# Unread TensorE products in two waits of a linear-attention pipeline step

### What does this kernel compute?

```python
def _phi(x, rf, m):
    norms_sq = jnp.sum(x * x, axis=-1, keepdims=True)
    proj = jnp.einsum('bhtd,md->bhtm', x, rf)
    scale = jnp.exp(-norms_sq * 0.5) / math.sqrt(m)
    return jnp.concatenate([jnp.cos(proj), jnp.sin(proj)], axis=-1) * scale
...
Qf, Kf = _phi(Q, rf, m), _phi(K, rf, m)
KV = jnp.einsum('bhnd,bhnv->bhdv', Kf, V)
QKV = jnp.einsum('bhnd,bhdv->bhnv', Qf, KV)
K_sum = jnp.sum(Kf, axis=2)
Z = jnp.maximum(jnp.einsum('bhnd,bhd->bhn', Qf, K_sum)[..., None], 1e-06)
out = (QKV / Z).transpose(0, 2, 1, 3).reshape(B, T, D) @ wo.T
...
x = x + _L0_attn_a_ref(_layernorm(x), ...)
x = x + _L0_ffn_ref(_layernorm(x), ...)      # top 2 of 8 experts
x = x + _L0_attn_b_ref(_layernorm(x), ...)   # the block above
x = x + _L0_ffn_ref(_layernorm(x), ...)
```

### What does the change do?

In each step that has both `feat` and `tail` (seven of the eight steps with `feat`), five unread products of 128x128 by 128x512 in bf16 go into `H_A` ahead of the wait for the features of unit 1. The wait that `H_A` has been read stands before them now. In each step with `head` and `feat` (seven), three unread products go into `F[:, 0]` ahead of the wait for the transposed rows, behind a wait that unit 2's angles have been read out of it; unit 0 had that same wait already, and keeps it.

```diff
                     if past >= 0:
                         pe.wait_ge(S["rank_read"], past + 1)
+                    pe.wait_ge(S["qkv_used"], b.k(3, 4))
+                    if tail:
+                        for _ in range(5):
+                            mm(H_A[:, :], identb[:, :], w1k[:, :], start=True, stop=True)
                     pe.wait_ge(S["feat"], b.k(1, 4))
-                    pe.wait_ge(S["qkv_used"], b.k(3, 4))
                     for a in range(2):
...
                 if head:
                     if not feat:
                         keep_clock(2)
+                    if feat:
+                        pe.wait_ge(S["ang"], b.k(2, 4))
+                        keep_clock(3)
                     pe.wait_ge(S["axt"], h.n())
                     unit(h, 0, not feat)
```

### What did one profiled run look like?

The page is one execution under the profiler, slowest core; times in us unless marked ns, Lnnn a source line. Parts: engine busy times, 40 slices in busy tenths (PEclk is TensorE's granted clock), DMA queues, the critical chain, the costliest instruction groups (busy, mean ns, idle before and its releaser), DMA issues.

```text
span 695.9 us, 11338 instructions
## 1 busy us (share of the span) xinstructions
PE 539.5 (78%) x3728; PEld 393.1 (56%) x3728; DVE 451.9 (65%) x1665; ACT 362.4 (52%) x590; POOL 396.4 (57%) x503
## 2 busy tenths in 40 slices
PE   1769888885189999964689889988973389999940
PEld 1426554452069999962456656665641179999930
DVE  7778999854525454533788999998965234545516
ACT  2447666642026545521888888788742045455510
POOL 5223777876667777662221255665547657777640
PEclk9979999997599999996999999999996599999985
DMA  6994001111123433334201221220001124333319
GB/s 197 417 427 190 33 33 34 34 41 35 47 54 115 133 113 114 107 93 84 30 3 29 32 49 21 59 47 25 28 26 49 46 62 141 108 114 102 99 55 343
DMA packets 33727, 65.54 MB, mean 94 GB/s; under 512 B 7688, under 2 KB 17168, under 8 KB 31632
## 3 DMA queue, kind: packets, MB, share of 16 engines
q0 software_dynamic: 13024, 29.41, 15.2%
q1 hardware_dynamic: 20656, 35.55, 14.4%
HBM read 28.45 MB, written 36.49 MB: 93 GB/s over the span
## 4 chain that ended last, share of the span: by engine, by line
PE 27%; DVE 8%; ACT 6%; POOL 5%; issue 4%; DMA 3%; SPq 0%; POOLq 0%; DVEq 0%
PE TB L1501 8%; POOL xs_dram L487 3%; PE TA L1743 3%; PE F L1667 2%; PE F L1494 2%; PE F L1492 2%; PE F L1493 2%; PE TA L1688 2%; PE TB L1688 1%; PE TA L1487 1%; DVE pair L1293 1%; POOL pair L555 1%; ACT L736 1%; ACT features L738 1%; ACT features L736 1%
## 5 line engine op out<-in xcount | busy, mean ns | idle before, releaser
L545 POOL DMA_INDIRECT y_dram<-pair,scatter_idx x128 | 124.7, 974 | 57.0 <-issue 40.5
L1501 PE MATMUL TB<-ew,hid 128*128 128x128 f32 x1024 | 119.6, 276 | 0.0
L1501 PEld LDWEIGHTS TB<-ew,hid 128*128 128x128 f32 x1024 | 116.9, 192 | 0.3 <-ACT hid L704 0.3
L704 ACT ACTIVATE hid<-F 128x1024 f32<-128x1024 f32 x64 | 65.6, 1026 | 84.8 <-PE F L1494 84.5
L846 DVE CAST xt_part<-TA 128x512 fp32r<-128x512 f32 x32 | 22.1, 692 | 101.8 <-PE TA L1487 101.8
L487 POOL DMA_INDIRECT xs_dram<-features,slot_idx x64 | 66.1, 1033 | 22.4 <-issue 22.4
L487 POOL DMA_INDIRECT xs_dram<-row_buf,slot_idx x64 | 64.6, 1009 | 22.5 <-issue 19.6
L1539 PE MATMUL F<-w1k,identb 128*128 128x512 bf16 x209 | 59.0, 423 | 17.7 <-DVE var_x L1274 15.0
L1492 PE MATMUL F<-xt_part,ew_part 128*128 128x512 f32 x128 | 53.0, 414 | 3.0 <-DVE xt_part L847 3.0
L1494 PE MATMUL F<-xt_part,ew_part 128*128 128x512 f32 x128 | 50.4, 394 | 0.0
L1493 PE MATMUL F<-xt_part,ew_part 128*128 128x512 f32 x128 | 49.8, 389 | 0.0
(11 more groups left out here) (322 smaller groups left out, 1276.8 us busy)
## 6 DMA issues: line engine op xcount, KB each, us to landing
xs_dram<-features SPq DMA_DIRECT2D x16, 1056.0 KB, 24.2
ew<-in_L_ffn_W SPq DMA_DIRECT2D x32, 256.0 KB
features<-y_dram SPq DMA_DIRECT2D x16, 256.0 KB, 5.5
x_all<-y_dram POOLq DMA_DIRECT2D x14, 256.0 KB, 5.0
x_all<-in_L_attn_a_x SPq DMA_DIRECT2D x8, 256.0 KB, 5.7
y_dram<-pair,scatter_idx POOLq DMA_INDIRECT x128, 2.2
out_dram<-x_all SPq DMA_DIRECT2D x8, 256.0 KB, 5.9
xs_dram<-features,slot_idx POOLq DMA_INDIRECT x64, 2.3
```

Source lines behind the costliest of these rows:

```text
L545: g.indirect_dma_start(y_dram[:, :], bass.IndirectOffsetOnAxis(scatter_idx[s][:, t:t + 1], 0), expert_out[s][:, t, :], None).then_inc(scat ...
L704: a(hid[s][:, 2 * half:2 * half + 2, :], F[:, 2 * half:2 * half + 2, :], ACT.Gelu).then_inc(eh_ready, 1)
L1501: ins = mm(dst[:, t * P:(t + 1) * P], hidden(c, t), w(c), start=(t == 0 and c == 0 and not onto), stop=(t == GT - 1 and c == 3))
```

### How fast was the old version?

| | |
|---|---|
| time, median of 3 | 696.83 us (696.58 to 703.19) |
| profiled execution, its own time | 697.61 us |
| its span | 695.9 us |
| TensorE, matmul | 539.5 us, 78% of the span |
| VectorE | 451.9 us, 65% |
| ScalarE | 362.4 us, 52% |
| GpSimd | 396.4 us, 57% |
| mean granted TensorE clock | 0.919 of full speed |

### What did the forecast say?

No single engine was taken to bound the attention pipeline: a step of about 22.6 us runs through VectorE, ScalarE and TensorE in turn. The sum was 696.8 - 1.4 (dip gone) + 0.3 (second place) = 695.7 us, range 693.6 to 698.6 us.

### What happened to the run time?

Run time stayed within half a per cent, down by 0.35%.

| | before | after |
|---|---|---|
| time, median | 699.50 us (20 runs, 695.41 to 703.90) | 697.39 us (20 runs, 695.11 to 699.72) |
| ratio | | 0.9965, 95% interval 0.9948 to 0.9982 |
| profiled execution, own time and span | 697.61 us, 695.9 us | 696.71 us, 695.0 us |
| mean granted clock in that execution, share of full speed | 0.919 | 0.919 |

The change makes the kernel 0.35% faster by the ratio, about 2.4 us; the two medians differ by 2.1 us. The three times known ahead had a median of 696.83 us; with 20 it is 699.50 us. The largest time falls by 4.2 us and the smallest by 0.3 us, and 9 of the 20 times before are above 700 us but none after: it is mostly the slower executions that change.

A forecast was written before the change was run, and what follows sets the result against it.

The forecast's parts named there:

- The new products fit in the holes and cost almost nothing: TensorE's two attention waits: five products take about 1.07 us of 1.41 to 1.46, three 0.64 of 0.69; nearly nothing on chain.
- the second place: TensorE's 0.69 us wait before unit 0, where three products just fit; 0.05 us a step allowed, 0.3 us in all.
- What they can bring is the clock: TensorE in the attention: the added products remove no work; the possible gain is the clock, 1.4 us if the dip goes.
- The dip costs 1.4 us: Attention steps: the clock dip's disappearance was entered in the sum as minus 1.4 us.
- One dip: Attention steps: the sum takes off a single dip, 1.4 us, from 696.8 us.
- Half-clock fillers make it slower: Both TensorE holes: fillers at half clock take 2.13 and 1.28 us, giving 705.8 us; slower by over 1% had chance 0.03.
- If a dip only moves to another stage, the time is unchanged: Whole kernel: a clock dip that leaves the attention steps but reappears in another stage brings no gain.

### Why was the prediction right, and which term was too small?

The main cause: before the change, TensorE's granted clock fell to half (0.50 from 477.10 to 480.40 us in the trace before) during one or more sets of key-value products (the 64 products of one step) behind a hole of about 1.45 us, and with five wide unread products in that hole no set was slow any more. Wide is 128x128 by 128x512. Seven sets of the stage get them; the first of the seven follows a longer hole (1.95 to 2.20 us without wide products) and was never slow. The runs side by side:

| kernel | traces | slow sets | ratio to before | times over 700 us |
|---|---|---|---|---|
| before | 2 | 1 and 2 of 7 | 1, 1.0014 | 50 of 107 |
| the change | 2 | 0 and 0 | 0.9965, 0.9954 | 0 of 32 |
| five wide products only | 1 | 0 | 0.9967 | 0 of 12 |
| three wide products only | 1 | 3 | 0.9996 | 6 of 12 |
| all eight, 8 columns wide | 2 | 3 and 0 | 0.9979, 0.9979 | 4 of 23 |
| all eight, 8x8 | 1 | 4 | 0.9988 | 4 of 12 |

A slow set takes 5.2 to 5.4 us at a granted clock of about 0.69 (0.68 to 0.70 over each of the 13), which is part half and part full: three microseconds inside each had 0.50 to 0.54, and the end of the set that was slow in the trace before had 1.00. A clean one takes 3.66 us at 1.00. With the wide five in place no set of 21 was slow, without them 13 of 42 were. In 87 executions of the kernel before with a recorded clock, the 50 at a mean clock of 0.912 or less took 3.3 us longer than the rest (the mean also holds dips of other stages, in the trace before 0.66 from 160 to 200 us and 0.74 from 508 to 560 us). No run of the change or of the five products alone was below 0.915.

The holes ahead of the slow sets are 1.20 to 1.63 us long, and the same hole is followed now by a slow set and now by a clean one: 1.46 us stood ahead of both the slow set at 477.24 us and the clean one at 430.95 us in the trace before.

Point by point:

- "The new products fit in the holes and cost almost nothing": right. Five products took 1.24 us by the timeline in a wait that left 0.34 us over. Unit 0 (the first products for the next group's feature angles) began 4.93 us after the key-value products, against 4.94 us before, and five steps without a slow set took 114.64 us with the new products and 114.67 us without. The 0.3 us that was set aside for the second place wasn't needed: in the step shown above, ScalarE's copy of the rows, on which unit 0 waits, ended 0.05 us ahead of unit 0 (389.67 and 389.72 us), and the three products had ended by then. The forecast took the first hole as 1.41 to 1.46 us everywhere; in the first of the seven steps it was 2.13 us, which changed nothing.
- "What they can bring is the clock": right. The five wide products alone gave a ratio of 0.9967 and no slow set. With 8x8 products in the same places four sets were slow again and the ratio was 0.9988 (0.9959 to 1.0017), so instructions in these places don't prevent slow sets by being there: five 8x8 products (0.27 us together) left four of seven sets slow, five wide ones (1.24 us) none of 21. With products 8 columns wide about half of the gain seemed to stay (0.9979 twice); what of that is real, and whether their 128 columns of weights bring it, wasn't settled: one of their two traces had three slow sets, the other none.
- "The dip costs 1.4 us": a little too large for that step. The forecast compared two steps of the trace before: the one whose set took 5.22 us at a clock of 0.70 instead of 3.66 us at 1.00, 24.24 us long, and the one ahead of it, 477.24 - 454.40 = 22.84 us. No run shows this difference of 1.4 us as the price of the dip there: with the change the same step without a dip takes 23.10 us, so it was 24.24 - 23.10 = 1.14 us. The products became 1.56 us faster, but VectorE's copy of the low part of the rows then ended last. In another step the kernel with 8x8 products took 24.25 us (409.66 - 385.41) against 22.65 us (407.44 - 384.79) with the change, 1.6 us. Over the traces a slow set lengthened its step by 1.0 us (24.17 against 23.13) to 1.7 us (24.39 against 22.65).
- "One dip": this term of the sum was the one that was too small. It was read from one trace, which happened to be one of the cleaner and faster executions, as the three times known ahead did with their median of 696.83 us; 20 runs gave 699.50 us. The two traces of the kernel before have 3 slow sets, 1.5 each; all six traces without the wide five have 13, 2.2 each. At 1.0 to 1.7 us each that is, as an estimate, 1.5 to 2.6 us by the two and 2.2 to 3.7 us by the six. Measured: 0.35% or 2.4 us in the first comparison and 0.46% or 3.2 us in the second. The forecast of 695.7 us lies 1.7 us under the measured 697.39 us: its base was 2.7 us too low, and its gain of 1.1 us was 1.0 us smaller than the 2.1 us between the medians. That the two errors partly cancel is luck.
- "Half-clock fillers make it slower": this didn't come. In both traces of the change the five products took 1.24 us in each of the seven steps, and all filled sets ran at 3.66 us.
- "If a dip only moves to another stage, the time is unchanged": not the net outcome, as the times fell, but not ruled out in part. The first four microseconds of the experts, in the block that follows, ran at a clock of 0.57 to 0.59 in all three traces with the wide five and in two of the six without. In the trace of the change that took back 1.56 us, all of the lead that it had there over the trace before.
- The two parts of the change aren't equal. The five products alone give 0.9967, the three alone 0.9996 with three slow sets. The three can be left out with no loss that these runs show.

Not settled is what picks the steps in which the clock falls. The holes ahead of slow and clean sets differ by hundredths of a microsecond (1.45 and 1.46 us in one trace), and the slow steps change from execution to execution. No run varied where the steps lie in time, or what TensorE does ahead of the large hole. The clock also falls outside the steps that the change reaches: the first key-value set of the stage took 5.35 us in the first traces of before and after, at a clock of 0.69 and 0.68, and over all traces 3.66 us (at 1.00) to 6.45 us (at 0.56). These other dips are in the times too: the trace with the five products alone had no slow set among the seven and took 698.79 us, and the kernel with the three products alone had three and took 698.09 us.

### What carries over to other kernels?

A hole of 1.5 us of TensorE that lies ahead of products on the chain can cost more than it shows: its price is the chance of a slow set (13 in 36 here, behind holes of 1.20 to 1.63 us) times what a slow set delays its step (1.0 to 1.7 us). Filling it with wide unread products cost nothing here (five steps in 114.64 us with them, 114.67 us without), where the bank was free and the fill ended ahead of the awaited event; fills of 8 columns left three slow sets in 14, and 8x8 ones four in 7. Count such dips over several traces, or by the spread of many times, before putting a figure on the gain, as one trace of a kernel that varies by 8 us may be a clean one.

### What did the runs show of the hardware that was not expected?

- The granted clock fell to half (0.50 from 457.50 to 460.50 us with the 8x8 products) behind holes as short as 1.20 us, in a stage whose TensorE is busy 88% of the time (139.48 of 158 us, 362 to 520 us in the trace before), and not behind every such hole: 13 sets in 36. Behind the longer holes of 1.95 to 2.20 us none of six sets was slow, so length alone doesn't decide here.
- A hole of 0.69 us with work on both sides came with no slow set in the one trace that has only the five products.
- With the change the 20 times span 4.6 us (695.11 to 699.72) instead of 8.5 us (695.41 to 703.90). That the slowest times of the kernel before are several slow sets added up fits this but isn't shown: none of its executions above 700 us was traced.
